# Regrouping the last eight edge tiles of a graph-network kernel and moving its own-row products into the group loop

## The chip, the cores and the metric

One core of one Trainium2 chip. The metric is the device time of one execution in microseconds (us), lower is better; the time before is the median of three executions.

## What is computed

A graph layer over 3125 nodes with 128 features and 103125 edges that are sorted by destination node. Layer normalisation and a relu give `h`. Then, cut to what matters:

```python
h = jnp.maximum(_layernorm(x, axis=-1), 0.0)
m = jnp.concatenate([h[src], edge_w], axis=1)        # edges x (128 + 3)
t = jax.nn.leaky_relu(m @ W1.T, negative_slope=0.01)
s = jax.ops.segment_sum(t, dst, num_segments=n_nodes)
deg = jax.ops.segment_sum(jnp.ones(...), dst, num_segments=n_nodes)
h_N = s / jnp.maximum(deg, 1.0)[:, None]
h_total = jnp.concatenate([h, h_N], axis=1)
out = x + jax.nn.relu(h_total @ W2.T + b2)
```

The product with W1 is split: the node half is computed once per node ("projected rows", `proj` in HBM and `p_parts` in SBUF) and looked up per edge; the half of the three edge attributes is computed per edge. The product with W2 is split too: `h @ W2a` are the "own rows" (`u_sb`), and the mean of the messages times W2b is added at the end.

## The kernel before, in words

**Tiles and groups.** 103125 edges are 806 tiles of 128 edges. A group is seven tiles, so there are 116 groups: 115 whole ones and a last one with a single tile. The last two are called LATE (group 114, seven tiles) and LAST (group 115, one tile). The last whole group that the loop handles in the regular way is 113.

**Start.** SyncE (SP) loads x in chunks, and then the small tables, among them the source numbers of the picked tiles (`last_i`). VectorE normalises chunk by chunk (lines 390 to 404); between chunks 1 and 2 it waits for `last_i` and writes a narrowed copy (L403), which SP stores to HBM (L214) and, once that has landed, broadcasts back row by row (`load_sources`, L218). TensorE and ScalarE turn each chunk into projected rows; SP stores these to `proj` (L225), and GpSimd subtracts the first bf16 part of four of the five chunks (L189, called from L265). After that, and when all of `proj` has landed (L267), GpSimd begins to gather.

**A group.** For each group GpSimd issues six indirect DMAs (L273), one for each tile, which fetch projected rows into one of two ring slots; the gather for group g waits until TensorE has added group g-2 (L271). The seventh tile is "picked": VectorE makes a one-hot matrix of its sources (L453, three groups ahead) and TensorE multiplies it with the rows held in SBUF, 75 matmuls (L678). In iteration g of its loop (L753) TensorE adds the gathered rows of g into PSUM (`add_gathered`, L689), sums the messages and counts of g-1 (`both`, L715 and L721), and then prepares g+1: edge attributes (`edge_part`, L668) and pick. Meanwhile ScalarE takes the slope product `low` (L342), VectorE the maximum (`leaky`, L502), ScalarE the high bf16 part (L349), VectorE the rest (L507), ScalarE the middle part (L351) and VectorE the least part (L511), all of it through the group's PSUM bank pair. `edge_part(g)` waits until the least part of g-2 is done (L662), since both groups use that bank pair.

**End.** After its loop TensorE issues, in this order: `edge_part(LAST)`, own rows for eight tiles, the sums of group 113, own rows for four tiles, `add_gathered(LATE)`, the counts of LATE and LAST, own rows for the other thirteen tiles, the transposes of the degree row (L778), `add_gathered(LAST)`, the message sums of LATE and LAST, and at last 25 products with W2b (L790). ScalarE copies own rows from PSUM in steps of up to four tiles (`keep_u`, L336): two steps before LATE's work and five after it. GpSimd adds b2 to each step (L285). VectorE adds the counts of LATE and LAST (L492), then makes the three parts of LATE and of LAST as in the loop, then the inverse degree, then adds both message sums (L492). The output stage is seven steps of up to four tiles: TensorE L790, ScalarE L377, VectorE L630 and L624 (GpSimd L291 and L293 for two of them), stores on SP (L244).

Of the kernel before, what the change touches and what calls it, by code (L numbers as in the profile page):

```python
# [3 lines left out]
P = 128  # L4
NODES, EDGES, EDIM = 3125, 103125, 3
F = 128
# [3 lines left out]
TPG = 7  # L10
GROUP = TPG * P
GROUPS = -(-EDGES // GROUP)
PICKED = 1
DMA_TILES = TPG - PICKED
HOT_STEP = 25
LAST_TILES = -(-(EDGES - (GROUPS - 1) * GROUP) // P)
assert LAST_TILES <= DMA_TILES
LAST_STAGED = GROUPS + 1
# [6 lines left out]
LATE, LAST = GROUPS - 2, GROUPS - 1  # L25

# [13 lines left out]
HOTS = 3  # L40
ID_BASE = 8192


def build(nc, x, src_cols, src_last, dst_cols, dst_rows, edge_rows, split_signs, w1a, w1b_rows, w2a, w2b, b2, proj, src_narrow, out):
# [8 lines left out]
    with ExitStack() as ctx:  # L53
# [21 lines left out]
        b2_all = sb("b2_all", [P, F])  # L75
# [5 lines left out]
        src_sb = sb("src_sb", [P, (LAST_STAGED + 1) * TPG], i32)  # L81
# [7 lines left out]
        ring = sb("ring", [P, 2, DMA_TILES, F])  # L89
# [11 lines left out]

        last_i = sb("last_i", [GROUPS, PICKED * P], i32)
        last_n = sb("last_n", [GROUPS, PICKED * P], i16)
        src_all = sb("src_all", [P, 2, PICKED * P], i16)
# [7 lines left out]
        res = norm  # L112

# [11 lines left out]
        src_pairs = ps[:, 7, 0:PICKED * P // 2]  # L125
# [5 lines left out]
        own_ps = [ps[:, 3, :], ps[:, 6, :]]  # L131
# [13 lines left out]
        u_ps, u_done, u_biased = sem("u_ps"), sem("u_done"), sem("u_biased")  # L145
# [4 lines left out]
        gathered = [sem("gathered0"), sem("gathered1")]  # L150
        edge_in = [sem("edge_in0"), sem("edge_in1")]
        src_all_in = [sem("src_all_in0"), sem("src_all_in1")]
# [9 lines left out]

        U_STEPS = -(-TILES // 4)
        U_BEFORE = 2
        U_EARLY = 2
        U_MIDDLE = 3
# [16 lines left out]

        POOL_RESTS = 4
# [9 lines left out]
        out_rows = out[0:FULL * P, :].rearrange("(t p) f -> p t f", p=P)  # L194
        x_rows = x[0:FULL * P, :].rearrange("(t p) f -> p t f", p=P)

        @block.sync
        def _(sp):
# [18 lines left out]
            def load_sources(g, s):  # L217
                sp.dma_start(src_all[:, s, :], src_narrow[ds(g, 1), :].to_broadcast([P, PICKED * P])).then_inc(src_all_in[s], 16)  # L218

            load_sources(0, 0)  # L220
            load_sources(1, 1)
# [9 lines left out]
            def next_sources(g, s):  # L231
                sp.wait_ge(hott_ready, g - 1)
                load_sources(g, s)

            next_sources(2, 0)
            for g in range(2, GROUPS):
                load_edges(g, g % 2)
                if g + 1 <= LATE:
                    next_sources(g + 1, (g + 1) % 2)
# [9 lines left out]
        def _(pool):  # L249
# [10 lines left out]
            nc.gpsimd.memset(ones_b[:, :], 1.0).then_inc(consts, 1)  # L260
            for c in range(POOL_RESTS):
# [15 lines left out]
            for g in range(LAST):  # L277
                gather(g, g % 2)
            gather(LAST, LAST % 2, LAST_TILES)
# [16 lines left out]
        def _(act):  # L296
# [10 lines left out]
            act.dma_start(b2_all[:, :], b2.to_broadcast([P, F])).then_inc(b2_in, 16)  # L307
# [25 lines left out]
            def keep_u(n):  # L333
                k = min(4, TILES - 4 * n)
                act.wait_ge(u_ps, n + 1)
# [504 lines left out]
```

## Time and profile before

| | us |
|---|---|
| median of three executions | 948.11 (947.67 to 948.62) |
| profiled execution, own time | 945.05 |
| its span | 943.2 |
| GpSimd busy | 691.3 (73%) |
| TensorE busy | 837.5 (89%) |
| VectorE busy | 783.6 (83%) |
| ScalarE busy | 345.5 (37%) |

The span runs from the first to the last instruction of the program. The profiled execution was 3.06 us faster than the median, and 1.85 us of its own time lie outside its span. A line such as L273 is line 273 of the kernel before. PE is TensorE, PEld its weight loads, DVE VectorE, ACT ScalarE, POOL GpSimd, SP SyncE; a q behind the name means its queue of issues.

### The profile page before, as it was taken

The numbers are of one execution on the slowest core, as the hardware profiler recorded it, in microseconds if no ns is written. First come the engines' busy times: TensorE is split into PE (matmuls) and PEld (weight loads), VectorE is DVE, ScalarE is ACT, GpSimd is POOL, SyncE is SP. The second block draws the span as 40 slices with busy tenths as digits, with TensorE's granted clock in tenths as the row PEclk, the third lists the DMA queues.
The fourth block names the chain that finished last, engine by engine and source line by source line (L and its number), as shares of the span: only waits on it lengthen the run. The fifth ranks groups of instructions, "written<-read, shape, count | busy, mean of one in ns | idle before, by whom it ended". The sixth has DMA issues, their size and how long they took to land.

```text
span 943.2 us, 30743 instructions
## 1 busy us (share of the span) xinstructions
PE 837.5 (89%) x12742; PEld 717.7 (76%) x12742; DVE 783.6 (83%) x1151; ACT 345.5 (37%) x407; POOL 691.3 (73%) x717
## 2 busy tenths in 40 slices
PE   4689899899999899999899899999899999999975
PEld 3578777788787777788787787788787788788764
DVE  7888888788888888888888888888888888888844
ACT  3533333333333333333333333333333333333333
POOL 3877777777777777777777777777777777777743
PEclk9889999999999999999999999999999999999987
DMA  6422222222222222222222222222222222222202
GB/s 162 115 61 71 66 68 66 67 68 68 70 69 68 66 68 67 68 67 69 67 69 67 68 68 68 65 69 71 66 68 68 66 68 69 67 70 69 62 21 69
DMA packets 66417, 65.97 MB, mean 70 GB/s; under 512 B 29996, under 2 KB 54690, under 8 KB 66244
## 3 DMA queue, kind: packets, MB, share of 16 engines
q0 software_dynamic: 22112, 45.33, 17.4%
q1 hardware_dynamic: 43436, 17.90, 7.4%
q8 instruction: 129, 2.11, 0.9%
q10 hardware_dynamic: 696, 0.26, 0.1%
q14 instruction: 44, 0.36, 0.1%
HBM read 60.17 MB, written 3.27 MB: 67 GB/s over the span
## 4 chain that ended last, share of the span: by engine, by line
POOL 69%; issue 23%; DVE 3%; PE 2%; ACT 1%; DMA 1%; SPq 0%; DVEq 0%; POOLq 0%
POOL ring L273 68%; PE ps L698 1%; DVE norm L387 1%; DMA last_i<-src_last 1%; DVE ps L507 1%; ACT t_middle L351 0%; PE ps L790 0%; DVE u_sb L630 0%; PE ps L689 0%; SPq L201 0%; POOL norm L189 0%; DVE stats L393 0%; DMA ring<-proj,src_sb 0%; DVE ps L502 0%; ACT t_high L349 0%
## 5 line engine op out<-in xcount | busy, mean ns | idle before, releaser
L273 POOL DMA_INDIRECT ring<-proj,src_sb x691 | 662.4, 959 | 210.5 <-issue 210.5
L678 PEld LDWEIGHTS ps<-p_parts,hot_t 128*128 128x128 bf16 x8625 | 493.1, 98 | 23.8 <-issue 0.9
L678 PE MATMUL ps<-p_parts,hot_t 128*128 128x128 bf16 x8625 | 502.2, 219 | 0.0
L689 PE MATMUL ps<-ring,ident 128*128 128x512 f32 x462 | 181.6, 516 | 67.2 <-DMA ring<-proj,src_sb 66.9
L453 DVE TENSOR_TENSOR hot_t<-ps,node_of 128x3200 bf16<-128x3200 int16 x114 | 207.9, 1824 | 3.9
L342 ACT ACTIVATE low_sb<-ps 128x896 f32<-128x896 f32 x116 | 105.8, 912 | 282.5 <-PE ps L689 282.5
L511 DVE TENSOR_TENSOR t_low<-ps,t_middle 128x896 bf16<-128x896 f32 x116 | 125.9, 1085 | 83.6 <-ACT t_middle L351 83.6
L689 PEld LDWEIGHTS ps<-ring,ident 128*128 128x128 f32 x462 | 79.1, 191 | 141.7 <-DMA ring<-proj,src_sb 80.8
L502 DVE TENSOR_TENSOR ps<-ps,low_sb 128x896 f32<-128x896 f32 x116 | 126.5, 1091 | 47.9 <-ACT low_sb L342 30.2
L349 ACT CAST t_high<-ps 128x896 bf16<-128x896 f32 x116 | 104.4, 900 | 146.1 <-DVE ps L502 144.9
L351 ACT CAST t_middle<-ps 128x896 bf16<-128x896 f32 x116 | 104.4, 900 | 134.7 <-DVE ps L507 134.7
L507 DVE TENSOR_TENSOR ps<-ps,t_high 128x896 f32<-128x896 f32 x116 | 126.7, 1092 | 2.2 <-ACT t_high L349 2.2
L715 PE MATMUL ps<-hot,t_high 128*128 128x64 bf16 x806 | 83.7, 194 | 3.0 <-DVE t_low L511 3.0
L715 PE MATMUL ps<-hot,t_low 128*128 128x64 bf16 x806 | 83.8, 194 | 0.0
L715 PE MATMUL ps<-hot,t_middle 128*128 128x64 bf16 x806 | 83.8, 194 | 0.0
L715 PEld LDWEIGHTS ps<-hot,t_middle 128*128 128x128 bf16 x806 | 72.2, 99 | 12.7 <-issue 0.3
L715 PEld LDWEIGHTS ps<-hot,t_high 128*128 128x128 bf16 x806 | 73.5, 99 | 8.5 <-issue 4.1
L481 DVE TENSOR_TENSOR hot<-dst_n,columns 128x448 bf16<-128x448 int16 x116 | 72.8, 628 | 1.5 <-issue 1.1
L715 PEld LDWEIGHTS ps<-hot,t_low 128*128 128x128 bf16 x806 | 72.4, 99 | 0.0
L668 PE MATMUL ps<-w_split,e_split 126*128 126x512 bf16 x231 | 65.7, 365 | 5.9 <-DVE e_split L421 5.0
L721 PE MATMUL ps<-hot,ones_b 128*128 128x64 bf16 x806 | 42.6, 194 | 0.0
L421 DVE SCALAR_TENSOR_TENSOR e_rest<-e_raw,signs 126x128 f32<-126x128 bf16 x116 | 40.8, 352 | 0.0
(59 smaller groups left out, 305.9 us busy)
## 6 DMA issues: line engine op xcount, KB each, us to landing
ring<-proj,src_sb POOLq DMA_INDIRECT x691
e_raw<-edge_rows SPq DMA_DIRECT2D x116, 63.0 KB
src_all<-src_narrow SPq DMA_DIRECT2D x115, 32.0 KB
proj<-p_sb SPq DMA_DIRECT2D x5, 320.0 KB, 3.4
out<-norm SPq DMA_DIRECT2D x6, 256.0 KB
x_sb<-x SPq DMA_DIRECT2D x4, 320.0 KB, 4.5
w_raw<-w1b_rows SPq DMA_DIRECT2D x1, 441.0 KB
src_sb<-src_cols SPq DMA_DIRECT2D x1, 413.0 KB, 8.3
```

The costliest lines, as they stand in the source:

```text
L273: nc.gpsimd.indirect_dma_start(ring[:, s, t, :], None, proj, bass.IndirectOffsetOnAxis(ap=src_sb[:, g * TPG + t:g * TPG + t + 1], axis=0)) ...
L342: nc.scalar.mul(low_sb[:, s, 0:tiles * F], z_ps[s][:, 0:tiles * F], SLOPE).then_inc(low_done, 1)
L349: nc.scalar.copy(t_high[:, s, 0:tiles].rearrange("p t f -> p (t f)"), whole).then_inc(high_done, 1)
L351: nc.scalar.copy(t_middle[:, s, 0:tiles].rearrange("p t f -> p (t f)"), whole).then_inc(middle_done, 1)
L453: nc.vector.tensor_tensor(hot_t[:, g % HOTS], source.unsqueeze(1).to_broadcast([P, TILES, P]), node_of[:, :, :], ALU.is_equal).then_inc(ho ...
L481: return nc.vector.tensor_tensor(dst, dst_n[:, ds(g * TPG, TPG)].unsqueeze(2).to_broadcast([P, TPG, WIN]), columns[:, ds(at, WIN)].unsquee ...
L502: nc.vector.tensor_tensor(whole, whole, low_sb[:, s, 0:tiles * F], ALU.max).then_inc(t_ready, 1)
L507: nc.vector.tensor_tensor(whole, whole, t_high[:, s, 0:tiles].rearrange("p t f -> p (t f)"), ALU.subtract).then_inc(rest_ready, 1)
L511: nc.vector.tensor_tensor(t_low[:, s, 0:tiles].rearrange("p t f -> p (t f)"), z_ps[s][:, 0:tiles * F], t_middle[:, s, 0:tiles].rearrange(" ...
L678: last = nc.tensor.matmul(z_ps[s][:, DMA_TILES * F:TPG * F], hot_t[:, g % HOTS, c, :], p_parts[:, c, part, :], start=False, stop=False)
L689: last = nc.tensor.matmul(z_ps[s][:, lo:hi], ident[:, :], rows[:, lo:hi], start=False, stop=True)
L715: last = nc.tensor.matmul(dst[:, 0:WIN], part, one_hots[:, t, :], start=(t == 0 and n == 0), stop=(t == tiles - 1 and n == 2))
```

## The change

1. The last eight of the 806 tiles are now two groups of four (LATE and LAST) in place of seven and one. All eight are gathered; none is picked. So 114 tiles are picked in place of 115, and 692 are gathered in place of 691.
2. The parts of LATE and LAST are made by VectorE alone (`end_parts`): the maximum is written to SBUF, its high part is read as the upper halves of the fp32 words, and two subtractions between SBUF tiles give the rest and the least part. ScalarE only does `low` for them.
3. The order at the end: TensorE does counts of LATE, gathered rows of LATE, counts of LAST, gathered rows of LAST, then the transposes and message sums; VectorE does the parts of LATE between the two count additions and those of LAST behind them.
4. Own rows: one tile in each of the loop iterations 2 to 26, at the end of TensorE's iteration, with b2 added by a second matmul of one row of ones; ScalarE copies each tile one iteration later. The GpSimd additions and the wait for them are gone; one memset (`ones_row`) is new.
5. The narrowed sources: written by VectorE after chunk 3 in place of chunk 1; four buffers for the broadcast in place of two; the broadcast of the third row is issued ahead of the stores of `proj`.

```diff
+END_TILES = -(-EDGES // P) - (GROUPS - 2) * TPG
+LATE_TILES = -(-END_TILES // 2)
+LAST_TILES = END_TILES - LATE_TILES
...
+def picked_tiles(g):
+    if g >= LATE:
+        return 0
+    return 2 if g in TWICE else 1
...
+        def own_tile(g):
+            return g - OWN_FROM if 0 <= g - OWN_FROM < TILES else None
...
-            load_sources(0, 0)
-            load_sources(1, 1)
+            for g in range(AHEAD):
+                load_sources(g)
...
-            def gather(g, s, tiles=DMA_TILES):
-                if g >= 2:
-                    pool.wait_ge(z_ready, g - 1)
-                for t in range(tiles):
+            def gather(g, s):
+                if g >= RING:
+                    pool.wait_ge(z_ready, g - RING + 1)
+                for t in range(GATHERED[g]):
...
-            pool.wait_ge(b2_in, 16)
-            for n in range(OUT_STEPS):
-                lo, hi = out_tiles(n)
-                pool.wait_ge(u_done, n + 1)
-                nc.gpsimd.tensor_tensor(u_sb[:, lo:hi, :], u_sb[:, lo:hi, :],
-                                        b2_all[:, :].unsqueeze(1).to_broadcast([P, hi - lo, F]), ALU.add).then_inc(u_biased, 1)
...
+            def keep_own(t):
+                act.wait_ge(u_ps, t + 1)
+                nc.scalar.copy(u_sb[:, t, :], own_ps).then_inc(u_done, 1)
...
             for g in range(1, LATE):
                 low(g, g % 2)
                 upper_parts(g, g % 2)
-            for n in range(U_BEFORE):
-                keep_u(n)
-            low(LATE, LATE % 2)
-            upper_parts(LATE, LATE % 2)
-            for n in range(U_BEFORE, U_STEPS):
-                keep_u(n)
+                if own_tile(g - 1) is not None:
+                    keep_own(own_tile(g - 1))
+            low(LATE, LATE % 2, LATE_TILES)
             low(LAST, LAST % 2, LAST_TILES)
-            upper_parts(LAST, LAST % 2, LAST_TILES)
...
-                if c == 1:
+                if c == 3:
 
                     dve.wait_ge(narrow_in, 16)
                     nc.vector.tensor_scalar(last_n[:, :], last_i[:, :], ID_BASE, None, ALU.add).then_inc(narrowed, 1)
...
+            def end_parts(n, g, s, tiles):
+                whole, rest = (a[:, n, 0:tiles].rearrange("p t f -> p (t f)") for a in (ends_t, ends_rest))
+                least = t_low[:, s, 0:tiles].rearrange("p t f -> p (t f)")
+                dve.wait_ge(low_done, g + 1)
+                if n == 0:
+                    dve.wait_ge(picked, PICKS)
+                nc.vector.tensor_tensor(whole, z_ps[s][:, 0:tiles * F], low_sb[:, s, 0:tiles * F], ALU.max).then_inc(t_ready, 1)
+                dve.wait_ge(t_ready, g + 1)
+                nc.vector.tensor_tensor(rest, whole, upper(whole), ALU.subtract).then_inc(rest_ready, 1)
+                dve.wait_ge(rest_ready, g + 1)
+                nc.vector.tensor_tensor(least, rest, upper(rest), ALU.subtract).then_inc(parts_ready, 1)
...
+            add_counts(0, LATE)
+            end_parts(0, LATE, LATE % 2, LATE_TILES)
+            add_counts(1, LAST)
             dve.sem_inc(all_counted, 1)
...
+            end_parts(1, LAST, LAST % 2, LAST_TILES)
...
+            def own_part(t):
+
+                if t > 0:
+                    pe.wait_ge(u_done, t)
+                nc.tensor.matmul(own_ps, h_t[:, t * P:(t + 1) * P], w2a_sb[:, :], start=True, stop=False)
+                nc.tensor.matmul(own_ps, ones_row[:, :], b2_row[:, :], start=False, stop=True).then_inc(u_ps, 1)
...
                 group(g - 1, 1 - s)
-                edge_part(g + 1, 1 - s)
-                pick(g + 1, 1 - s)
+                if g + 1 < LATE:
+                    edge_part(g + 1, 1 - s)
+                    pick(g + 1, 1 - s)
+                else:
+                    edge_part(LATE, 1 - s, LATE_TILES)
+                if own_tile(g) is not None:
+                    own_part(own_tile(g))
             edge_part(LAST, LAST % 2, LAST_TILES)
...
+            counts(0, LATE, LATE_TILES)
+            add_gathered(LATE, LATE % 2)
+            counts(1, LAST, LAST_TILES)
+            add_gathered(LAST, LAST % 2)
             pe.wait_ge(all_counted, 1)
```

`OWN_FROM` is 2, `AHEAD` 3, `RING` 2, and `TWICE` is empty. `ends_t` and `ends_rest` lie in the first two of the three buffers of the source one-hots, which are free once the last pick is done.

## Rows read from the trace of the kernel before

**Rows 1.** The page: the chain that ended last by engine, and its costliest group.

```profile
POOL 69%; issue 23%; DVE 3%; PE 2%; ACT 1%; DMA 1%; SPq 0%; DVEq 0%; POOLq 0%
L273 POOL DMA_INDIRECT ring<-proj,src_sb x691 | 662.4, 959 | 210.5 <-issue 210.5
```

**Rows 2.** Timeline of GpSimd, first and last gather: start us, duration us, instruction [idle before].

```profile
30.68 1.75 POOL L273 DMA_INDIRECT ring<-proj,src_sb  x1 [0.18 <-issue]
...
902.43 0.95 POOL L273 DMA_INDIRECT ring<-proj,src_sb  x1 [0.30 <-issue]
```

**Rows 3.** The chain of waits in order of time: landing of group 112's last gather.

```profile
878.52 2.83 DMA ring<-proj,src_sb
```

**Rows 4.** Timeline of all engines from 898 to 926 us, same columns.

```profile
898.79 4.35 PE L678 MATMUL ps<-p_parts,hot_t 128*128 128x128 bf16 x75
...
902.87 1.09 DVE L511 TENSOR_TENSOR t_low<-ps,t_middle 128x896 bf16<-128x896 f32 x1 [0.97 <-ACT t_middle L351]
...
909.61 0.92 ACT L342 ACTIVATE low_sb<-ps 128x896 f32<-128x896 f32 x1 [2.85 <-PE ps L689]
...
910.01 0.22 DVE L492 TENSOR_TENSOR sums<-sums,ps 128x64 f32 x1 [1.02 <-PE ps L721]
...
911.51 1.10 DVE L502 TENSOR_TENSOR ps<-ps,low_sb 128x896 f32<-128x896 f32 x1 [0.63 <-DVE sums L492]
...
916.16 4.21 PE L698 MATMUL ps<-w2a_sb,h_t 128*128 128x128 f32 x18 [5.38 <-ACT u_sb L336]
...
920.30 1.80 PE L778 MATMUL ps<-ident,sums 1*128 1x1 f32 x25
...
924.13 0.29 DVE L511 TENSOR_TENSOR t_low<-ps,t_middle 128x128 bf16<-128x128 f32 x1 [0.33 <-ACT t_middle L351]
...
925.64 8.30 PE L790 MATMUL ps<-w2b_sb,sums 128*128 128x128 f32 x50 [0.82 <-DVE sums L492]
```

**Rows 5.** Windows of 1 us: PE, PEld, DVE, ACT, POOL busy, granted clock, DMA.

```profile
914.00:915.00 1.00, 0.00 (x0) 0.00 (x0) 0.68 (x1) 0.29 (x1) 0.00 (x0) 0.50 0.00 0
```

**Rows 6.** Timeline of TensorE, one stretch at half clock and one at full.

```profile
48.49 2.90 PE L689 MATMUL ps<-ring,ident 128*128 128x512 f32 x4 [4.22 <-DMA ring<-proj,src_sb]
...
52.81 0.92 PE L668 MATMUL ps<-w_split,e_split 126*128 126x512 bf16 x2
...
57.76 1.51 PE L689 MATMUL ps<-ring,ident 128*128 128x512 f32 x4
60.31 0.19 PE L715 MATMUL ps<-hot,t_high 128*128 128x64 bf16 x1 [1.04 <-DVE t_low L511]
...
61.12 0.56 PE L668 MATMUL ps<-w_split,e_split 126*128 126x512 bf16 x2
```

**Rows 7.** Timeline of one group in the loop, and own rows at full clock.

```profile
90.61 1.09 DVE L502 TENSOR_TENSOR ps<-ps,low_sb 128x896 f32<-128x896 f32 x1
...
93.80 0.91 ACT L351 CAST t_middle<-ps 128x896 bf16<-128x896 f32 x1 [1.17 <-DVE ps L507]
...
904.12 2.02 PE L698 MATMUL ps<-w2a_sb,h_t 128*128 128x128 f32 x16
```

**Rows 8.** Groups of instructions by shape: busy, mean ns | idle before.

```profile
L336 ACT COPY u_sb<-ps 128x128 f32<-128x128 f32 x1 | 0.3, 272 | 0.0
L698 PE MATMUL ps<-w2a_sb,h_t 128*128 128x128 f32 x50 | 8.5, 336 | 5.4 <-ACT u_sb L336 5.4
```

**Rows 9.** Timeline at the start, VectorE and GpSimd.

```profile
10.48 0.23 DVE L403 TENSOR_SCALAR last_n<-last_i 116x128 int16<-116x128 int32 x1 [1.27 <-DMA last_i<-src_last]
...
24.43 6.07 POOL L189 TENSOR_TENSOR norm<-p_sb,p_parts 128x640 f32<-128x640 f32 x2 [3.34 <-ACT p_parts L331]
```

**Rows 10.** Line 225 (stores of proj): ns min/median/max, first and last start; landing.

```profile
L225 SPq DMA_DIRECT2D proj<-p_sb x5: 360/428/597, 22.6 to 27.1; - x5
...
DMA to landing us min/median/max: 2.7/3.4/4.2
```

**Rows 11.** Waits of SP's queue from 0 to 60 us: us in total, times, longest.

```profile
SPq L218 <- DMA src_narrow<-last_n: 10.7, 1, 10.7
```

More of the change, by code:

```diff
@@ L25, with tiles_of, gathered_by @@
 LATE, LAST = GROUPS - 2, GROUPS - 1
+TWICE = ()
+def picked_tiles(g):
+    if g >= LATE:
+        return 0
+    return 2 if g in TWICE else 1
+def tiles_of(g):
+    return TPG if g < LATE else (LATE_TILES, LAST_TILES)[g - LATE]
+GATHERED = [tiles_of(g) - picked_tiles(g) for g in range(GROUPS)]
+FIRST_PICK = [sum(picked_tiles(n) for n in range(g)) for g in range(GROUPS + 1)]
+PICKS = FIRST_PICK[GROUPS]
+PICK_ROWS = -(-PICKS // 2)
+assert PICK_ROWS <= P
+def gathered_by(g):
+    return sum(GATHERED[g % RING:g + 1:RING])
 TILES = -(-NODES // P)
@@ L40 @@
 HOTS = 3
+AHEAD = 3
+SOURCE_SLOTS = 4
+OWN_FROM = 2
 ID_BASE = 8192
@@ L112, in build @@
         res = norm
+        ends_t, ends_rest = (hot_t[:, n].rearrange("p c e -> p (c e)").bitcast(fp32)[:, 0:8 * F].rearrange("p (n t f) -> p n t f", n=2, f=F)
+                             for n in range(2))
         def upper(a):
@@ L541, in next_sources @@
             def next_sources(g):
-                if g + 3 <= LATE:
-                    one_hot_sources(g + 3)
+                if g + AHEAD < LATE:
+                    for k in range(FIRST_PICK[g + AHEAD], FIRST_PICK[g + AHEAD + 1]):
+                        one_hot_sources(k)
             def group(g, s):
@@ L591, in _, with add_counts @@
             dve.wait_ge(summed, LATE + SLOT_CREDIT)
-            for n, g in enumerate((LATE, LAST)):
+            def add_counts(n, g):
                 dve.wait_ge(counts_ready, n + 1)
@@ L671, in pick @@
             def pick(g, s, arriving=False):
-                pe.wait_ge(hott_ready, g + 1)
-                for part in range(3):
-                    if arriving:
-                        pe.wait_ge((parts0, parts1, parts2)[part], CHUNKS)
-                    for c in range(TILES):
-                        last = nc.tensor.matmul(z_ps[s][:, DMA_TILES * F:TPG * F], hot_t[:, g % HOTS, c, :], p_parts[:, c, part, :],
-                                                start=False, stop=False)
-                last.then_inc(picked, 1)
@@ L682, in add_gathered @@
-            def add_gathered(g, s, tiles=DMA_TILES):
-                pe.wait_ge(gathered[s], 16 * (DMA_TILES * (g // 2) + tiles))
-                rows = ring[:, s].rearrange("p t f -> p (t f)")
-                for lo, hi in ((0, BANK), (BANK, DMA_TILES * F)):
-                    if lo < tiles * F:
-                        hi = min(hi, tiles * F)
+                for k in range(FIRST_PICK[g], FIRST_PICK[g + 1]):
+                    t = TPG - FIRST_PICK[g + 1] + k
+                    pe.wait_ge(hott_ready, k + 1)
+                    for part in range(3):
+                        if arriving:
+                            pe.wait_ge((parts0, parts1, parts2)[part], CHUNKS)
+                        for c in range(TILES):
+                            last = nc.tensor.matmul(z_ps[s][:, t * F:(t + 1) * F], hot_t[:, k % HOTS, c, :], p_parts[:, c, part, :],
+                                                    start=False, stop=False)
+                    last.then_inc(picked, 1)
@@ L689, in add_gathered @@
+            def add_gathered(g, s):
+                pe.wait_ge(gathered[g % RING], 16 * gathered_by(g))
+                rows = ring[:, g % RING].rearrange("p t f -> p (t f)")
+                for lo, hi in ((0, BANK), (BANK, GATHERED[g] * F)):
+                    if lo < hi:
+                        hi = min(hi, GATHERED[g] * F)
                         last = nc.tensor.matmul(z_ps[s][:, lo:hi], ident[:, :], rows[:, lo:hi], start=False, stop=True)
                 last.then_inc(z_ready, 1)
-            def own_part(n):
-                if n >= 2:
-                    pe.wait_ge(u_done, n - 1)
-                for j in range(min(4, TILES - 4 * n)):
-                    t = 4 * n + j
-                    last = nc.tensor.matmul(own_ps[n % 2][:, j * P:(j + 1) * P], h_t[:, t * P:(t + 1) * P], w2a_sb[:, :],
-                                            start=True, stop=True)
-                last.then_inc(u_ps, 1)
+            def own_part(t):
[3 more added lines that the diff above has]
+                nc.tensor.matmul(own_ps, ones_row[:, :], b2_row[:, :], start=False, stop=True).then_inc(u_ps, 1)
@@ L752, in _ @@
             pe.wait_ge(meta_in, 16)
+            pe.wait_ge(w2_in, 32)
+            pe.wait_ge(b2_in, 16)
             for g in range(1, LATE):
```

163 lines of the change are left out of this document (72 added, 91 removed).

## The prediction

> **What bounds the kernel now.** I read the page's chain first. It is GpSimd for 69% of the span and issue for 23%, and the one costly group on it is the 691 indirect gathers, which never pause for more than their own issue gap: 210.5 us of idle time over 691 is 0.30 each [rows 1]. The first gather starts at 30.68 and the last at 902.43 [rows 2]; 690 steps in 871.75 us are 1.263 us each, 7.58 us per group of six. So I split the span in three: 30.7 us ahead of the first gather, 872.7 us in which GpSimd paces everything, and 39.9 us of tail behind the last gather's end at 903.38. The change adds one gather but none that something waits for (below); it can only win in the first and third part, and can only lose in the second by making GpSimd wait.
>
> The tail is where the timeline must be read closely. The least part of group 113 is ready at 902.87 + 1.09 = 903.96; that frees the PSUM banks for LAST. From there to the products with W2b at 925.64 pass 21.68 us [rows 4]. In them TensorE does own rows, LATE's gathered rows, counts; then VectorE and ScalarE hand LATE's 896 columns back and forth; then TensorE waits 5.38 us for a ScalarE copy of own rows and does 18 own-row matmuls in 4.21 us (the granted clock is at half, 1.2 GHz [rows 5]); transposes 1.80; and only then LAST's small group, whose least part ends at 924.13 + 0.29 = 924.42 [rows 4].
>
> **The change part by part.**
>
> *Own rows leave the tail (edit 4).* The twelve tiles that TensorE did between 903.96 and 908 and the thirteen from 916.16 are gone from there, with ScalarE's copies and GpSimd's additions. What is late next is worked out as a new chain below.
>
> *The new tail.* It starts at the same 903.96, since groups up to 113 are unchanged. But the pick for LATE is gone, so TensorE, which before worked on it from 898.79 to 903.14 [rows 4], now has nothing from about 899 on. For the clock I take this from the rows: in the old tail TensorE went idle just before 911 (916.16 - 5.38) and by 914 its granted clock was half [rows 4, 5]. The new gap of five us is about as long as that one. So I forecast half clock when the tail's work arrives. At half clock, from 903.96:
> - edge part of LAST, 512 of 896 columns: 0.92 x 4/7 = 0.53; at full clock 0.56 x 4/7 = 0.32 [rows 6];
> - sums and counts of group 113, 28 matmuls: from the end of gathered rows at 48.49 + 2.90 = 51.39 to 52.81 = 1.42; full 0.81 (60.31 to 61.12) [rows 6];
> - counts of LATE, four of such 28: 0.20; full 0.12;
> - gathered rows of LATE, two thirds of a group's 768 columns: 2.90 x 2/3 = 1.93; full 1.51 x 2/3 = 1.01 [rows 6].
> They sum to 4.08 (full 2.26), so 908.04 (full 906.22). Then ScalarE's slope product for 512 columns, between 0.92 for 896 and 0.27 for a 128-column pass [rows 4, 8]: 0.60, to 908.64. VectorE's three operations for 512 columns, between 1.10 (896) and 0.29 (128) [rows 4]: 0.70 each, 2.10, with 0.2 for hand-overs: 910.94. No row shows this subtraction with both operands in SBUF at this size; the bounds are 0.29 and 1.10 each, and I take the interpolation since the cost per column is that of the same engine and data type. The addition of LAST's counts: two additions fill the 1.50 us from 910.01 to 911.51 [rows 4], so 0.75: 911.69. LAST's three operations with theirs, 2.2: 913.89 (2.10 and 0.1). TensorE's transposes (1.80) and LATE's twelve sums (0.61) run beside that, from 911.7 to 914.1. From the end of LAST's least part to the W2b products it was 925.64 - 924.42 = 1.22 before [rows 4], with inverse degree and both additions in it; I take it again: 915.11. That is **10.5 us earlier** than 925.64. The output stage is unchanged, and began at half clock before as well; I cost it at nothing, with up to 1.5 us to be won if the clock is full there (50 matmuls took 8.30; own rows ran 16 in 2.02, which would be 6.3 for 50 [rows 4, 7], and not all of the 2.0 difference is on the path).
>
> By the Trainium skill (TensorE: Matmul & The Clock Gate, "What's actually happening") the throttled clock is the default and activity is what releases it. This rule speaks against removing the pick work: by it the tail starts at half clock and the gain is 10.5; without it, the sum would be 12.3.
>
> *One more gather.* The last starts 1.25 later, at 903.68, and by the landing time of 2.83 [rows 3] its rows are there at 906.5. TensorE turns to them after 908.04. Cost nothing; at full clock it would still be covered by VectorE, which is busy with LATE until 909.
>
> *Own rows in the loop (edit 4).* 25 iterations get four matmul instructions (each fp32 product is issued as two: sixteen for eight tiles) and one ScalarE copy. Sixteen took 2.02 [rows 7], so four take 0.50; the copy 0.27 [rows 8]. The ring that matters: TensorE waits for the copy of the tile before, which ScalarE does only after its middle part, and the next gathered rows are queued behind this wait. From the start of `leaky` to the end of the middle part is 93.80 + 0.91 - 90.61 = 4.10 [rows 7]; copy 0.30, own part 0.55, gathered rows 1.51 [rows 6], slope 0.95, and `leaky` again: 7.41, with hand-overs 7.5. GpSimd's group is 7.58 [rows 2]. So the ring just fits, and even a little over would be absorbed: GpSimd needs the gathered rows of g-2, and the ones at 57.76 to 59.27 belong to group 2, while group 4's first gather is the 25th: by the mean step at 30.68 + 24 x 1.263 = 61.0, and later in fact, as the first ones are longer (1.75 in place of 0.95 [rows 2]). I take 3 us of room. Cost 0; upper bound below. SP's and GpSimd's queues are not passed by this step. The copy adds 0.27 to an engine that is 37% busy.
>
> *Parts by VectorE in SBUF (edit 2)* replace three ScalarE passes and their hand-overs; they are in the sum above. They wait for the last pick, which is long done.
>
> *Start (edit 5).* VectorE loses a 1.27 us wait and moves 0.23 of work back [rows 9], so normalising and all behind it comes some 1.3 earlier: GpSimd's last subtraction, which ended at 24.43 + 6.07 = 30.50 [rows 9] just ahead of the first gather, ends at 29.2. But the gather also needs `proj`: the stores are issued from 22.6 to 27.1, the last landed 2.7 later, 29.8 [rows 10]. SP reaches them only after the narrowed sources have landed (a 10.7 us wait [rows 11]) and now after three broadcasts in place of two. If one more costs the 0.4 to 0.9 of a neighbour's issue and transfer, `proj` lands at 30.2 to 30.7. So the first gather moves by -0.5 to +0.2; I take **0**. The new memset lies in idle time of GpSimd.
>
> **Sum.** 943.2 - 10.5 = 932.7 for the span, 945.05 - 10.5 = 934.55 for the profiled execution's own time. That one lay 3.06 under the median of 948.11, so against the median: **937.6 us**. A measurement of this kernel can tell about 0.2% (1.9 us) from no change.
>
> **The rivals.**
> - *The clock stays full* (chance 0.20). For it: the gap may fall so that it is not counted, as the clock stayed full for about three us of the old gap. The chain then starts 1.82 sooner: 12.3 us, 935.8; with a full-clock output stage 934.3.
> - *The narrowed sources come late* (0.10). The store is issued at some 15.2 in place of 10.7. If its landing takes 10.7 us again, it lands at 25.9, three broadcasts are out at 27.2 and five stores at 29.4, the last landing 2.7 to 3.4 later, near 32.5: first gather 2 us late, 939.6. For it: the wait [rows 11]. Against: such a long landing for so small a store is one behind others that were issued earlier; it would then end at the same time however late it is issued.
> - *Own rows make the ring a little too long* (0.10). At 7.9 us per group, 25 groups are 8 us longer than GpSimd's, less 3 us of room: 5 us lost, 942.6.
> - *Own rows stall GpSimd for good: slower than before* (0.05). Mechanism: the four matmuls do not overlap at all. One lasts 0.336 with drain [rows 8]; four in a row with weight loads are then up to 1.9 in place of 0.5, the ring is 8.9, and 25 x (8.9 - 7.58) - 3 = 30 us are lost against 10.5 won: 967. It decides from 25 x (ring - 7.58) - 3 = 10.5, a ring of 8.1 us. Against: own rows issue at 0.126 each in the row at full clock.
> - The forecast itself has 0.55. That the change does nothing is hard to see, as the own rows visibly leave the tail; it is in the range's rest.
>
> **How the numbers follow.** The forecast's own range is 936.5 to 939 (VectorE's SBUF operations at 0.55 to 0.85 each, six of them: -0.9 to +0.9; start -0.5 to +0.2). Full clock takes it down to 934.3, a late start and a light own-row stall up to some 941; I give 934.0 to 941.5, which leaves out the heavy stall and part of the light one. Faster by over 0.2%: 0.55 + 0.20 + 0.10 + 0.10 less a little, 0.93; within 0.2%: 0.02; slower: 0.05.
>
> **What would show it.** Right: the first gather starts within 0.5 us of 30.7; gathers keep a gap of 0.30 through groups 2 to 26; the last starts near 903.7; the granted clock is 0.5 between 904 and 908; gathered rows of LATE end near 908, W2b products start near 915; no own rows behind 250 us. Wrong: idle time of GpSimd ahead of gathers between 50 and 250 us that ended with TensorE's gathered rows; a first gather at 32 or later; VectorE's three end operations at 1 us each or with gaps; TensorE's clock at full from 904; an output stage that is longer than 17.6 us.

## The result and the profile after

The change made the kernel faster, by less than forecast: a median of 942.24 us (939.76 to 942.97, four executions) against 948.37 (947.67 to 949.55), a ratio of 0.9929 with a 95% interval of 0.9908 to 0.9951. That is 6.1 us where 10.5 were forecast, and the time lies 0.7 us above the forecast range. Beside the later experiments the same kernel gave 0.9933 (0.9913 to 0.9953).

The two profiled executions differ by less, 943.2 against 941.2 of span: that of before lay 3 us under its median, that of after 0.7 over it. So each part is read by itself. First GpSimd, on the page of after: the chain by engine, then its costliest group, and the first and last gathers in the timeline.

```profile
POOL 70%; issue 23%; DVE 2%; PE 2%; DMA 1%; ACT 1%; ACTq 0%; SPq 0%; DVEq 0%; POOLq 0%
L301 POOL DMA_INDIRECT ring<-proj,src_sb x692 | 669.6, 968 | 214.9 <-issue 210.6
```

```profile
30.36 3.62 POOL L301 DMA_INDIRECT ring<-proj,src_sb  x1 [4.25 <-DMA proj<-p_sb]
34.28 0.96 POOL L301 DMA_INDIRECT ring<-proj,src_sb  x1 [0.30 <-issue]
...
909.59 0.95 POOL L301 DMA_INDIRECT ring<-proj,src_sb  x1 [0.30 <-issue]
```

The first gather starts where it was forecast (30.36; 30.68 in [rows 2]), but lasts 3.62 us in place of 1.75. The last one starts at 909.59, where 903.68 was forecast. The mean of one gather is 968 ns; it was 959 [rows 1]. GpSimd never waited for TensorE: its idle time is the 0.30 of issue, and the one wait for `proj`. The gathers themselves became longer, 9 ns on average and 6.2 us over 692 of them, 1.87 of it in the first.

Then the tail of after, TensorE and VectorE from the last regular group on (timeline; start, duration, instruction):

```profile
910.21 1.09 DVE L524 TENSOR_TENSOR t_low<-ps,t_middle 128x896 bf16<-128x896 f32 x1 [0.97 <-ACT t_middle L366]
911.36 0.61 PE L691 MATMUL ps<-w_split,e_split 126*128 126x512 bf16 x1 [5.23 <-DVE t_low L524]
...
914.33 0.39 PE L746 MATMUL ps<-hot,ones_b 128*128 128x64 bf16 x4 [0.58 <-issue]
914.62 2.08 PE L714 MATMUL ps<-ring,ident 128*128 128x512 f32 x2
...
916.74 0.60 ACT L358 ACTIVATE low_sb<-ps 128x512 f32<-128x512 f32 x1 [6.55 <-PE ps L714]
917.36 0.69 DVE L533 TENSOR_TENSOR hot_t<-ps,low_sb 128x512 f32<-128x512 f32 x1 [2.18 <-ACT low_sb L358]
918.09 0.69 DVE L535 TENSOR_TENSOR hot_t<-hot_t 128x512 f32<-128x512 f32 x1
...
920.25 2.37 PE L806 MATMUL ps<-ident,sums 1*128 1x1 f32 x25 [2.04 <-DVEq L629]
...
921.73 0.69 DVE L537 TENSOR_TENSOR t_low<-hot_t 128x512 bf16<-128x512 f32 x1
...
924.43 7.41 PE L817 MATMUL ps<-w2b_sb,sums 128*128 128x128 f32 x50 [0.42 <-DVE sums L507]
```

From the least part of group 113 (911.30) to the W2b products (924.43) it is 13.13 us, against 21.68 before [rows 4]: 8.55 us gained, 10.55 forecast. TensorE had idled 5.23 us ahead of it, and the windows of the tail show the clock at half for most of it, with a stretch at full in between (the granted clock is the third number from the end):

```profile
911.00:912.00 1.00, 0.61 (x1) 0.10 (x1) 0.31 (x1) 0.00 (x0) 0.00 (x0) 0.50 0.28 66
918.00:919.00 1.00, 0.20 (x1) 0.00 (x0) 0.93 (x3) 0.60 (x1) 0.00 (x0) 1.00 0.00 0
921.00:922.00 1.00, 1.00 (x12) 1.00 (x12) 0.96 (x2) 0.00 (x0) 0.00 (x0) 0.50 0.00 0
```

The output stage behind it took 941.2 - 924.43 = 16.8 us, 0.8 less than before.

Last, one iteration with an own tile, TensorE and ScalarE's copy, GpSimd and VectorE of after:

```profile
153.84 4.35 PE L703 MATMUL ps<-p_parts,hot_t 128*128 128x128 bf16 x75
157.78 0.27 ACT L370 COPY u_sb<-ps 128x128 f32<-128x128 f32 x1
158.10 0.49 PE L721 MATMUL ps<-w2a_sb,h_t 128*128 128x128 f32 x2
158.52 0.48 PE L722 MATMUL ps<-b_row,ones_row 1*128 1x128 f32 x2
158.94 1.56 PE L714 MATMUL ps<-ring,ident 128*128 128x512 f32 x4
```

```profile
154.36 0.94 POOL L301 DMA_INDIRECT ring<-proj,src_sb  x1 [0.30 <-issue]
155.60 1.07 POOL L301 DMA_INDIRECT ring<-proj,src_sb  x1 [0.30 <-issue]
156.98 1.03 POOL L301 DMA_INDIRECT ring<-proj,src_sb  x1 [0.31 <-issue]
158.32 0.94 POOL L301 DMA_INDIRECT ring<-proj,src_sb  x1 [0.30 <-issue]
```

```profile
155.24 0.62 DVE L496 TENSOR_TENSOR hot<-dst_n,columns 128x448 bf16<-128x448 int16 x1
155.85 1.10 DVE L520 TENSOR_TENSOR ps<-ps,t_high 128x896 f32<-128x896 f32 x1
156.85 0.34 DVE L436 SCALAR_TENSOR_TENSOR e_split<-e_rest,signs 126x128 f32<-126x128 bf16 x1
157.91 1.09 DVE L524 TENSOR_TENSOR t_low<-ps,t_middle 128x896 bf16<-128x896 f32 x1 [0.72 <-ACT t_middle L366]
```

Three things are to be seen. First, TensorE's busy time has no gap: the own step takes 0.84 us (158.10 to 158.94), and gathered rows start every 7.71 us (151.23, 158.94, 166.64). Yet it waits for ScalarE, though not for long: the copy of the tile before ends at 157.78 + 0.27 = 158.05, and each of the 24 later own products starts 0.05 us behind such an end. From the first matmul of the pick to the own product it is 4.26 us (153.84 to 158.10); it was 4.19 (61.49 to 65.68) for the first own product, which has no copy to wait for. Second, GpSimd, whose six bare gathers take 6 x 1.248 = 7.49, also goes round in 7.71, without a wait: two of its six gathers are longer than 0.94, by 0.13 and 0.09. Third, these two start while VectorE runs the node one-hot (L496) and the edge split (L436), the operations with both inputs in SBUF.

That holds for all of them. Of the 688 gathers behind the first three before, 51 lasted over 1.0 us, and every one of them started inside L481, L421 or the cast of L479 (the two operations named above, and, once, a cast whose single input is in SBUF). After, 106 of 689 are over 1.0, and all 106 started inside L496 or L436. No gather that started in an operation with an input in PSUM (L502, L507, L511, the source one-hots) was over 1.0 in either.

The theories for the experiments: **A**, own rows make TensorE's group 7.71, and GpSimd, whose bare group is 7.49, loses the difference of 0.22 per group through VectorE, in 25 groups (5.5 us); **B**, own rows are hidden as forecast, and chance in the start and in where gathers fall took the rest. Against both stands the question of how much the half clock costs in the tail.

### The profile page after: what moved, and what is told of

Its sections match the earlier page's. It is cut to its first block, busy times and chain, and to the rows that moved or that the text cites. A ratio compares the mean times of both kernels' runs of the same rounds, so it can differ in the third digit from the quotient of the medians.

```text
span 941.2 us, 30681 instructions
## 1 busy us (share of the span) xinstructions
PE 845.5 (90%) x12714; PEld 721.3 (77%) x12714; DVE 780.1 (83%) x1149; ACT 344.1 (37%) x421; POOL 688.5 (73%) x712
## 4 chain that ended last, share of the span: by engine, by line
POOL 70%; issue 23%; DVE 2%; PE 2%; DMA 1%; ACT 1%; ACTq 0%; SPq 0%; DVEq 0%; POOLq 0%
POOL ring L301 70%; DVE norm L402 1%; DMA proj<-p_sb 0%; DVE stats L408 0%; DMA ring<-proj,src_sb 0%; DMA x_sb<-x 0%; PE ps L817 0%; PE ps L714 0%; DVE norm L648 0%; ACT ps L392 0%; PE ps L740 0%; PE ps L663 0%; PE ps L806 0%; PE ps L678 0%; DVE u_sb L653 0%
## 5 line engine op out<-in xcount | busy, mean ns | idle before, releaser
L301 POOL DMA_INDIRECT ring<-proj,src_sb x692 | 669.6, 968 | 214.9 <-issue 210.6
L703 PEld LDWEIGHTS ps<-p_parts,hot_t 128*128 128x128 bf16 x8550 | 487.9, 98 | 23.5 <-issue 0.7
L703 PE MATMUL ps<-p_parts,hot_t 128*128 128x128 bf16 x8550 | 497.1, 220 | 0.0
L358 ACT ACTIVATE low_sb<-ps 128x896 f32<-128x896 f32 (+1 forms) x116 | 105.8, 912 | 296.4 <-PE ps L714 296.4
L496 DVE TENSOR_TENSOR hot<-dst_n,columns 128x448 bf16<-128x448 int16 x116 | 71.7, 618 | 1.3 <-issue 1.1
L436 DVE SCALAR_TENSOR_TENSOR e_rest<-e_raw,signs 126x128 f32<-126x128 bf16 x116 | 41.4, 357 | 0.0
```

Of the source, the lines that this page charges most:

```text
L301: nc.gpsimd.indirect_dma_start(ring[:, s, t, :], None, proj, bass.IndirectOffsetOnAxis(ap=src_sb[:, g * TPG + t:g * TPG + t + 1], axis=0)) ...
L358: nc.scalar.mul(low_sb[:, s, 0:tiles * F], z_ps[s][:, 0:tiles * F], SLOPE).then_inc(low_done, 1)
L496: return nc.vector.tensor_tensor(dst, dst_n[:, ds(g * TPG, TPG)].unsqueeze(2).to_broadcast([P, TPG, WIN]), columns[:, ds(at, WIN)].unsquee ...
L703: last = nc.tensor.matmul(z_ps[s][:, t * F:(t + 1) * F], hot_t[:, k % HOTS, c, :], p_parts[:, c, part, :], start=False, stop=False)
```

## Experiments on the own rows

**Own rows left out.** Ratio 0.9887 (0.9861 to 0.9914), median 938.73. This kernel leaves out `h @ W2a` and b2.

```diff
         def own_tile(g):
-            return g - OWN_FROM if 0 <= g - OWN_FROM < TILES else None
+            return None
...
+            nc.gpsimd.memset(u_sb[:, :, :], 0.0).then_inc(consts, 1)
```

> The changed kernel without any own-row work in the loop (own rows and b2 are left out, u_sb is zeroed by GpSimd at the start). Theory A (own rows make TensorE's group 7.71 us in iterations 2 to 26, longer than GpSimd's bare 7.49, and GpSimd is slowed to the same 7.71 with two long gathers per group): these groups return to about 7.5 and the time is 4 to 6 us under the changed kernel's, near 937. Theory B (own rows are hidden as predicted, the missing gain comes from the first gather of 3.6 us and from chance in where gathers fall): within 1.5 us of the changed kernel.

**Own step in two halves**, product in one iteration, bias in the next, over 50 iterations. Ratio 0.9895 (0.9869 to 0.9922), median 939.33.

```diff
-            return g - OWN_FROM if 0 <= g - OWN_FROM < TILES else None
+            return g - OWN_FROM if 0 <= g - OWN_FROM < 2 * TILES else None
...
+                if own_tile(g - 1) is not None and own_tile(g - 1) % 2 == 1:
+                    keep_own(own_tile(g - 1) // 2)
...
+            def own_part(half):
+                t = half // 2
+                if half % 2 == 0:
+                    if t > 0:
+                        pe.wait_ge(u_done, t)
+                    nc.tensor.matmul(own_ps, h_t[:, t * P:(t + 1) * P], w2a_sb[:, :], start=True, stop=False)
+                else:
+                    nc.tensor.matmul(own_ps, ones_row[:, :], b2_row[:, :], start=False, stop=True).then_inc(u_ps, 1)
```

> The changed kernel with the product of an own tile in one iteration and its bias product in the next, over iterations 2 to 51. TensorE's group is then about 6.87 + 0.42 = 7.29, under 7.49. Theory A: no group is stretched, so nearly all of the 4 to 6 us come back, like the kernel without own rows. Theory B: no change, within 1.5 us. A third theory, that own rows cost by the amount of work and not by the longest engine, expects the same time as the changed kernel too, since the work is the same.

**Own product twice.** Ratio 0.9978 (0.9961 to 0.9994), median 947.83.

```diff
+                nc.tensor.matmul(own_ps, h_t[:, t * P:(t + 1) * P], w2a_sb[:, :], start=True, stop=True)
                 nc.tensor.matmul(own_ps, h_t[:, t * P:(t + 1) * P], w2a_sb[:, :], start=True, stop=False)
```

> The changed kernel with the own product issued twice per tile: 0.42 us more of TensorE in each of 25 iterations, a group of 8.13. Theory A: all of it is paid, 10 to 10.5 us more than the changed kernel, since GpSimd has already been slowed to TensorE's pace. Theory B (3 us of room and then stalls against 7.58): 25 x (8.13 - 7.58) - 3 = 10.8 against nothing for the changed kernel, so 10 too, but own_none then equals the changed kernel.

The changed kernel beside later runs:

> The changed kernel itself, beside the others. Both theories: a ratio of about 0.993 to before, as measured at first; it fixes the difference to the version with halved own steps (0.9895): 3 us by theory A, under 1.5 by theory B.

Against the changed kernel's 0.9933, the two kernels with shorter groups gain 0.0046 and 0.0038, 4.4 and 3.6 us, and the longer one loses 0.0045, 4.3 us. The intervals of the first two overlap that of the changed kernel a little, so the own-row stretch itself is the better witness. Its windows count gathers (last x) in 184 us: own rows left out, in halves, as changed, doubled.

```profile
61.00:245.00 184.00, 170.41 (x2684) 146.38 (x2683) 158.41 (x223) 66.99 (x75) 139.79 (x146) 1.00 0.26 67
```

```profile
61.00:245.00 184.00, 178.26 (x2679) 152.25 (x2677) 156.13 (x220) 67.85 (x84) 139.79 (x146) 0.98 0.26 67
```

```profile
61.00:245.00 184.00, 184.00 (x2693) 156.49 (x2690) 154.85 (x217) 68.82 (x95) 140.28 (x144) 1.00 0.25 67
```

```profile
61.00:245.00 184.00, 184.00 (x2678) 157.54 (x2677) 151.14 (x212) 67.17 (x92) 141.33 (x141) 1.00 0.25 65
```

TensorE is busy for all of the 184 us in the last two, and there fewer gathers fit in. How much time that is, the timelines tell: own rows lie between about 65 and 251 us, and the 25th and the 175th gather, 25 groups apart, start at

| kernel | 25th | 175th | between |
|---|---|---|---|
| before | 62.40 | 252.82 | 190.42 |
| own rows left out | 61.94 | 252.50 | 190.56 |
| in halves | 61.79 | 252.11 | 190.32 |
| as changed | 63.63 | 255.78 | 192.15 |
| as changed, beside later runs | 63.16 | 255.92 | 192.76 |
| own product doubled | 63.07 | 260.61 | 197.54 |

So own rows cost these 25 groups 1.6 to 2.4 us, not theory A's 5.5. Without them a group takes 7.62 here and not the bare 7.49, since it holds long gathers anyway. The rest of the 3.6 to 4.4 us between the medians isn't in these groups; some of it may be in the start, as the two kernels that gained reach the 25th gather 1.2 to 1.8 us sooner in their profiles; how the start fell in the other executions is not known.

Halving moves the same work and gives the 2 us back, so it is not the amount of work, but that one group is longer than GpSimd's. Theory B falls for the own rows; what it says of the start comes below.

The size of the doubled step was expected wrongly: a second product of the same kind costs 0.21 us, not 0.42, and the group is 7.92 (gathers at 149.60, 157.52). 25 times the added 0.21 is 5.3; the stretch grew by 4.8 to 5.4, and the median by 4.3. The mechanism again without a wait, the long gather now 1.28:

```profile
149.45 0.62 DVE L496 TENSOR_TENSOR hot<-dst_n,columns 128x448 bf16<-128x448 int16 x1
```

```profile
149.60 1.28 POOL L301 DMA_INDIRECT ring<-proj,src_sb  x1 [0.30 <-issue]
151.19 1.03 POOL L301 DMA_INDIRECT ring<-proj,src_sb  x1 [0.30 <-issue]
157.52 1.29 POOL L301 DMA_INDIRECT ring<-proj,src_sb  x1 [0.30 <-issue]
```

It started 0.15 us behind the one-hot's start, and the one of the changed kernel 0.36 behind it (155.60 against 155.24); both end 1.43 behind it (150.88 and 156.67). So the earlier a gather meets the one-hot, the more it loses: GpSimd gets ahead of VectorE's cycle until its gather meets the one-hot early enough to lose exactly what it is ahead. Here too each own product starts 0.05 behind the end of a copy. So what sets the period is the ring from the gathered rows over VectorE and ScalarE to the copy and back, with TensorE's own work only 0.07 us shorter. A kernel with two own buffers, to take that wait away, wasn't tried, as no PSUM bank is free for the second.

## Experiments on VectorE and the gathers

One dummy maximum of 448 columns on VectorE per group, in its 0.72 us of idle time ahead of the least part, on top of the version in halves. The two kernels differ in one input only.

```diff
             def least_part(g, s):
+                if g > 0:
+                    nc.vector.tensor_tensor(scratch[:, :], x_sb[:, 0:4, :].rearrange("p t f -> p (t f)")[:, 0:448], x_sb[:, 4:8, :].rearrange("p t f -> p (t f)")[:, 0:448], ALU.max)
                 dve.wait_ge(middle_done, g + 1)
```

and, for the other, `ps[:, 7, 64:512]` as first input.

> The version with halved own steps plus one dummy maximum on VectorE of 448 fp32 columns in each group (0.62 us), put where VectorE idles 0.72 us ahead of the least part, both inputs in SBUF. Port theory (a gather that starts while VectorE runs an operation with both inputs in SBUF is held until that operation ends): gathers that start in it become long, about 0.2 to 0.6 us once a group, 15 us or more in all. Rival (gathers are stretched by the pace of TensorE alone, or by DMA traffic): nothing changes, since VectorE's own group stays under 7.49.

> The same dummy maximum with the first input in PSUM (a PSUM bank that only VectorE uses then), the same columns and the same slot. Port theory: no gather starts to be long because of it, the time is that of the version with halved own steps within 1.5 us. If VectorE's extra work as such costs, it is as slow as the variant with both inputs in SBUF.

With both inputs in SBUF the ratio is 1.0056 (1.0036 to 1.0076; one of its ten executions took 2150 us, is left out of this, and is not explained), with one in PSUM 0.9895 (0.9869 to 0.9921), that of the version in halves to the last digit. The dummy costs VectorE the same in both (by shape: busy, mean ns):

```profile
L526 DVE TENSOR_TENSOR scratch<-x_sb 128x448 f32<-128x448 f32 x113 | 69.9, 619 | 0.0
```

```profile
L526 DVE TENSOR_TENSOR scratch<-ps,x_sb 128x448 f32<-128x448 f32 x113 | 69.7, 617 | 0.0
```

and only the first lengthens the gathers, from 961 to 983 ns, which over 692 is 15.2 us; by the two ratios the kernel is 15.3 us slower:

```profile
L302 POOL DMA_INDIRECT ring<-proj,src_sb x692 | 680.0, 983 | 215.3 <-issue 210.6 <-DMA proj<-p_sb 4.7
```

```profile
L302 POOL DMA_INDIRECT ring<-proj,src_sb x692 | 665.2, 961 | 215.3 <-issue 210.6 <-DMA proj<-p_sb 4.8
```

In the first, 76 gathers started inside the dummy, and 62 of them lasted over 1.0 us; in the second 91 did, and none was over 1.0. So a gather that meets a VectorE operation with two SBUF inputs is held. The Trainium skill says of such an operation (SBUF — State Buffer, "Who interferes with whom") that it contends with a GpSimd instruction that reads SBUF, as its second input comes through the shared read interface. The gather reads its row numbers from SBUF, so by that rule the two contend, and these traces agree with their 62 of 76.

**The start.** Two kernels touch it. One writes the narrowed sources after chunk 1 again; ratio 0.9943 (0.9921 to 0.9965), within the changed kernel's interval.

```diff
-                if c == 3:
+                if c == 1:
```

> The changed kernel with the narrowed sources written after chunk 1 again (one part of edit 5 undone). VectorE waits 1.3 us again. In the changed kernel the first gather waited 4.25 us for the stores of proj, so the start should not depend on VectorE being 1.3 us earlier: same time within 1 us, first gather between 30.3 and 30.9. If the start was gained by edit 5, it is 1 us or more slower.

The first gather starts at 31.05, and the second is the long one there, 3.69. So moving the narrowing moved the first gather by 0.7 at most, a little more than the 30.9 that was expected; the fourth starts at 37.98, against 36.79 in the changed kernel, and whether that is the narrowing's doing stays open. The other kernel breaks VectorE's row of third parts, on top of the version in halves:

```diff
             for c in range(1, CHUNKS):
                 third_part(c)
-            one_hot_sources(1)
+                if c == 2:
+                    one_hot_sources(1)
```

> The version with halved own steps, with one source one-hot of VectorE moved between the third parts of chunks 2 and 3, so that its row of operations with both inputs in SBUF (3.0 us) is broken in two. Port theory: the first gather no longer lasts about 3 us, and the gathers behind it keep the 1 to 2 us that this saves (0.9895 goes to 0.988). Rival (the long first gather is a first-use cost, such as loading code): it stays at 1.2 to 3.6 us as chance has it, and nothing is gained.

The changed kernel first, then this one (VectorE's third parts, then the first gathers):

```profile
29.91 3.02 DVE L455 TENSOR_TENSOR p_parts<-norm,p_parts 128x640 bf16<-128x640 f32 x4
```

```profile
29.83 1.55 DVE L455 TENSOR_TENSOR p_parts<-norm,p_parts 128x640 bf16<-128x640 f32 x2
...
33.29 1.55 DVE L455 TENSOR_TENSOR p_parts<-norm,p_parts 128x640 bf16<-128x640 f32 x2
```

```profile
31.36 1.17 POOL L301 DMA_INDIRECT ring<-proj,src_sb  x1 [5.34 <-DMA proj<-p_sb]
32.84 0.96 POOL L301 DMA_INDIRECT ring<-proj,src_sb  x1 [0.30 <-issue]
34.10 1.55 POOL L301 DMA_INDIRECT ring<-proj,src_sb  x1 [0.30 <-issue]
```

In the changed kernel the first gather, from 30.36 to 33.98, ends 1.05 after the row of third parts does (32.93), about the length of a free gather. Here it takes 1.17. The ratio is 0.9880 (0.9865 to 0.9895), against 0.9895 for the version in halves. That is 1.4 us, in the right direction but within the intervals, and the medians alone (939.24 and 939.33) do not differ; the start varies too, and in this profile `proj` landed a microsecond later. The long gather is not a first-use cost, since it was the second one with the narrowing after chunk 1. But the row of third parts doesn't explain all of it either. In the kernel without own rows the same row met two gathers, and neither was held to its end:

```profile
31.79 3.02 DVE L456 TENSOR_TENSOR p_parts<-norm,p_parts 128x640 bf16<-128x640 f32 x4
```

```profile
32.21 1.21 POOL L302 DMA_INDIRECT ring<-proj,src_sb  x1 [0.30 <-issue]
33.73 1.16 POOL L302 DMA_INDIRECT ring<-proj,src_sb  x1 [0.30 <-issue]
```

And in the version in halves the first gather started 0.36 us into the row (30.48 against 30.12) and took only 1.50. Why some gathers wait out the row and others don't stays open, and so does what it costs in the median.

## Experiments on the tail

**Clock kept up** by dummy matmuls into the free bank, on top of the version in halves. Ratio 0.9880 (0.9860 to 0.9900).

```diff
                     edge_part(LATE, 1 - s, LATE_TILES)
+                    pe.wait_ge(u_done, TILES)
+                    keep_warm(70)
...
             add_gathered(LAST, LAST % 2)
+            keep_warm(30)
```

> The version with halved own steps plus dummy matmuls on TensorE into a PSUM bank that is free by then: 70 in the gap that the removed pick left, 30 ahead of the transposes. Clock theory (the tail behind group 113 runs at half clock because TensorE idled for five us): the granted clock stays 1.0 through the sums of group 113 and LATE's gathered rows, W2b products start 1.5 to 2.5 us earlier after the least part of group 113, and the total falls by 1.5 to 3 us. Rival (the tail is paced by VectorE and by waits for landings): the clock is full but the total moves by less than 0.7 us.

```profile
907.00:908.00 1.00, 0.66 (x24) 0.68 (x24) 0.00 (x0) 0.00 (x0) 0.00 (x0) 1.00 0.00 0
...
914.00:915.00 1.00, 0.85 (x14) 0.85 (x14) 0.78 (x2) 0.00 (x0) 0.00 (x0) 1.00 0.03 8
...
918.00:919.00 1.00, 1.00 (x7) 1.00 (x7) 0.00 (x0) 0.00 (x0) 0.00 (x0) 0.50 0.00 0
```

The clock is full up to the W2b products. From group 113's least part to them it is now 917.55 - 906.55 = 11.0 us; 12.36 in the version in halves (907.93 to 920.29), 13.13 in the changed kernel, where the transposes also ran mostly at half clock (2.37 against 1.70). So the half clock costs 1.4 to 2.1 us, as the prediction's two sums had it (1.82). Each of these is one profile, though: in the nine profiles with this tail and no dummy matmuls the stretch took 12.06 to 13.63 us, all above the 11.0. The medians (939.33 and 937.05) differ by 2.3, with overlapping intervals. The output stage still starts at half.

**Own rows alone**, in the kernel before, with its old last groups; GpSimd still adds b2 at the end. Ratio 0.9928 (0.9914 to 0.9941).

> The kernel before with own rows alone moved into the loop (half of the iterations carry a product, b2 is still added by GpSimd, at the end), and the old last groups of seven and one tile with their handing back and forth. If the gain of the change is the own rows' leaving the tail: W2b products start about 13.5 us after the least part of group 113 (21.7 before, 12.4 with halved own steps in the new tail), ratio 0.990 to 0.992. If the regrouping and the parts in SBUF carry half of the gain or more: over 17 us and a ratio of 0.994 or more.

It is 16.6 us from group 113's least part (907.13) to the W2b products (923.72), between the two outcomes that were set out. Taken as they stand, own rows leaving the tail give 5.1 of the 21.7, and the regrouping with parts in SBUF another 4.2 (12.36). But this kernel has a delay that the changed kernel has not, and the one before only in part (there the same one-hot took 1.68 us beside two additions). GpSimd does its seven additions of b2 in one row behind the last gather, and VectorE's node one-hot of LAST, both of whose inputs are in SBUF, takes 5.13 us in place of 0.62:

```profile
906.54 8.16 POOL L283 TENSOR_TENSOR u_sb<-u_sb,b_all 128x512 f32<-128x512 f32 x7
```

```profile
909.26 5.13 DVE L476 TENSOR_TENSOR hot<-dst_n,columns 128x448 bf16<-128x448 int16 x1
```

LAST's counts wait for this one-hot, and LATE's maximum waits for the counts: it starts at 915.80, while its slope product was ready at 913.28. The delay is 1.8 to 2.5 us, an estimate: 2.5 is up to that slope product, 1.8 if LAST's counts had followed LATE's at once (912.69) with the hand-overs as they are. So own rows' share is nearer 7 than 5.1, the regrouping's nearer 2 than 4.2, and much of the miss of 13.5 is this. No run has the old tail without it.

**All three**: halves, clock kept up, the break at the start, and TensorE's register loads of the last groups moved into its idle gap.

```diff
                     pe.wait_ge(u_done, TILES)
+                    more = {n: windows_beyond(n) for n in (LATE, LAST)}
                     keep_warm(70)
```

> Halved own steps, dummy matmuls that keep the clock in the tail, the break at the start, and TensorE's register loads for the last two groups done before its idle gap in place of behind the sums of group 113 (0.87 us of waiting there). If the parts add up: 0.988 of before (warm tail) less 0.001 to 0.0015 for the start and 0.0006 for the loads, so 0.986. If the register loads only move the wait to VectorE, the last part gives nothing.

Ratio 0.9843 (0.9828 to 0.9857), median 934.53 beside 950.04: the fastest kernel of the study, 15.5 us under the kernel before, and faster than the 0.986 that the parts were expected to add up to. The least part of group 113 ends at 908.09, and the W2b products:

```profile
917.87 1.44 PE L826 MATMUL ps<-w2b_sb,sums 128*128 128x128 f32 x5 [0.65 <-DVE sums L508]
```

That is 9.78 us, 1.2 less than with the loads behind the sums. Ahead of LATE's counts TensorE had waited 0.87 there, marked issue (0.58 above, at half clock); now they follow the sums of group 113 without a gap. So the loads were on the path.

## Why the prediction was off

- **What bounds the kernel** held: GpSimd is 70% of the chain, and no gather waited for the ring.
- **Tail**: right in its mechanism, 8.55 in place of 10.55. VectorE's operations took 0.69 each (0.70 forecast), the slope product 0.60 (0.60), the clock was mostly at half. Mis-sized: from group 113's least part to LATE's gathered rows 5.40 in place of 4.08, with 0.58 of register loads in it, which the sum had not counted; and from LAST's least part to W2b 2.01 in place of 1.22, as the transposes took 2.37 in place of 1.80 and LAST's message sums are twelve matmuls in place of three.
- **One more gather**: it delays group 113 by nothing, as forecast.
- **Own rows in the loop** is the step that failed: "cost 0". The ring that it named is the one that closed, as each own product starts 0.05 us behind the end of a copy. But it was summed to 7.41, 7.5 with hand-overs, and measured 7.71. The term that was too small is the own part: 0.55 in the sum, from sixteen matmuls in a row in the old tail, and 0.84 behind a pick and in front of gathered rows. The second half of the step was that "even a little over would be absorbed" by 3 us of room. It took GpSimd as independent of VectorE. The room was never used: the gathers were lengthened instead, and no wait shows it. The cost was 1.6 to 2.4 us in the 25 groups. The rival of a ring a little too long (7.9 us, 5 us lost) had the right cause; it was to lose by waits once the room was used up, and that did not happen. The sign that was to show such a loss, idle time of GpSimd ended by gathered rows, did not come.
- **Comparing 7.5 with a mean of 7.58** hid it. The mean step of 1.263 before holds long gathers too; a group of GpSimd without any is 7.49.
- **Start**: 0 forecast for the first gather's begin, -0.3 measured; that a gather can be held there for 2 us was not seen, although [rows 2] has 1.75 for the first against 0.95. By the 25th gather the changed kernel is 0.8 to 1.2 us behind the one before.
- **The sum**: 10.5, less 2.0 (tail), less 1.7 (25 groups), less 1.2 (start), and 0.8 more from the output stage, is 6.4, and 6.1 was measured by the medians. The two profiled executions are only 2.1 apart (945.05 and 942.97). The rest lies between the 175th gather and group 113's least part, 651.14 us in the profile of before and 655.52 in that of after, a stretch in which the changed kernel has no own rows and the same groups; in the other kernels, bar the one with the SBUF dummy, it is 652.50 to 655.82. So the profile of before was a quick one there, which fits its 3 us under the median.

## What to carry to other kernels

An engine that is free of waits is not free: where GpSimd issues the bounding gathers, count the VectorE operations with two inputs in SBUF, and let one of the inputs come from PSUM where that is possible. Whether work moved "into the slack" is free is decided against the bounding engine's bare period (7.49 here), not its mean (7.58); what it costs if it isn't is measured against what the same stretch took without it (7.62). And it may be spread finer: the same work in halves over twice the iterations cost nothing that the timelines show. Where two engines share, look both ways: the one-hot that waited for GpSimd's additions lost 4.5 us. In a serial tail, look for the idle gap ahead of it, for the clock and for register loads that could be done there.

## What was not expected of the hardware

- A gather of 0.945 us mostly grew to between 1.0 and 1.4 when it started inside a 0.62 us VectorE operation with two SBUF inputs, and to 3.6 at a row of four such operations, but not at every such row; the gather right behind a lengthened one was mostly 1.03 too, even where it met only a 0.34 us one.
- VectorE was held too: a VectorE one-hot of 0.62 us took 5.13 while GpSimd ran a row of additions.
- GpSimd locked to TensorE's period (7.71, 7.92) with no semaphore between them ending a wait, through VectorE, whose cycle follows TensorE.
- An fp32 product of 128x128 by 128 took 0.25 us for each tile in a row of eight, 0.42 behind a product with another kind of weights, and 0.21 when it repeated the same one.
